# The first two heads' loads issued by ScalarE instead of SyncE, in an attention kernel with a routed feed-forward

**Profiler page.** One profiled execution on the slowest core, in us unless ns is written; L12 is line 12 of the kernel. 1 busy time (PEld: TensorE's weight loads), 2 busy tenths in 40 slices (PEclk: granted clock), 3 DMA queues, 4 the chain that ended last, 5 costly groups with the idle time before them and its releaser, 6 DMA issues. The chain is left out here.

```text
span 1483.9 us, 33763 instructions
## 1 busy us (share of the span) xinstructions
PE 1378.8 (93%) x13020; PEld 451.8 (30%) x13020; DVE 1224.0 (82%) x2624; ACT 1281.6 (86%) x1631; POOL 341.9 (23%) x421
## 2 busy tenths in 40 slices
PE   5886799999999999999999999999999999998998
PEld 3452122223222232222322322223222222232226
DVE  5887898888888888888888888888888888888803
ACT  5654599999999899999999999999999999997991
POOL 2774135200110031001110211001100310004761
PEclk9997599999999999999999999999999999999999
DMA  5453201211221122112111122112211211113443
GB/s 181 152 175 113 93 28 47 75 47 55 68 62 51 47 64 63 50 47 60 55 56 44 54 68 62 51 47 61 67 49 48 59 55 51 35 39 122 74 64 121
DMA packets 81214, 102.35 MB, mean 69 GB/s; under 512 B 24353, under 2 KB 64689, under 8 KB 80542
## 3 DMA queue, kind: packets, MB, share of 16 engines
q1 hardware_dynamic: 63180, 69.15, 14.1%
q0 software_dynamic: 13296, 27.35, 8.0%
q10 hardware_dynamic: 4578, 3.71, 0.9%
HBM read 69.84 MB, written 25.46 MB: 64 GB/s over the span
## 5 line engine op out<-in xcount | busy, mean ns | idle before, releaser
L1280 ACT ACTIVATE probs<-st_ps 128x1024 f32<-128x1024 f32 x1024 | 1016.0, 1035 | 16.8 <-PE st_ps L1494 6.7
L1307 DVE TENSOR_REDUCE chunk_max<-wide_ps 128x1 f32<-128x512 f32 x1234 | 819.2, 685 | 150.3 <-PE wide_ps L1484 142.0
L1509 PE MATMUL o_ps<-probs,vh 128*32 128x256 f32 x8192 | 656.3, 392 | 18.5 <-ACT o_acc L1266 18.4
L1494 PE MATMUL st_ps<-q_st,k_st 51*128 51x512 f16 x2048 | 633.6, 384 | 0.0
L1484 PE MATMUL wide_ps<-k_st,q_st 48*128 48x512 f16 x1234 | 436.7, 385 | 7.9 <-DVE chunk_max L1307 4.4
L1484 PE MATMUL wide_ps<-f_st,q_st 48*128 48x512 f16 x742 | 285.3, 385 | 16.5 <-DVE chunk_max L1307 11.4
L1246 ACT ACTIVATE apart_abs<-wide_ps 128x512 f32<-128x512 f32 x371 | 225.5, 608 | 82.2 <-PE wide_ps L1484 55.8
L1509 PEld LDWEIGHTS o_ps<-probs,vh 128*32 128x32 f32 x8192 | 161.4, 108 | 367.5 <-issue 316.8
L1313 DVE CUSTOM_DVE_ANT_0 fold_sum<-wide_ps,apart_abs 128x512 bf16<-128x512 f32 x371 | 252.3, 680 | 2.1 <-PE wide_ps L1484 2.0
L1484 PEld LDWEIGHTS wide_ps<-k_st,q_st 48*128 48x128 f16 x1234 | 110.9, 93 | 303.9 <-issue 208.5
L1184 POOL COPY vh<-v_sb 128x256 f32<-128x256 f32 x32 | 12.5, 397 | 766.4 <-ACT o_acc L1266 758.1
(11 more groups left out here) (150 smaller groups left out, 748.0 us busy)
## 6 DMA issues: line engine op xcount, KB each, us to landing
q_st<-qk_parts SPq DMA_DIRECT2D x192, 64.0 KB
k_st<-qk_parts SPq DMA_DIRECT2D x192, 64.0 KB
qk_parts<-parts SPq DMA_DIRECT2D x16, 512.0 KB, 3.4
ffn_sorted<-y_tile SPq DMA_DIRECT2D x40, 128.0 KB, 2.0
xn<-xn_sb SPq DMA_DIRECT2D x8, 512.0 KB, 3.1
o_t<-o_acc SPq DMA_DIRECT2D x128, 32.0 KB
rden_t<-rden SPq DMA_DIRECT2D x32, 128.0 KB, 2.7
v_sb<-in_L_attn_x_dram SPq DMA_DIRECT2D x4, 1024.0 KB, 10.4
```

Of the source, the lines that this page charges most:

```text
L1280: nc.scalar.activation(probs[kt % P_BUFS][:, half * (L // 2):(half + 1) * (L // 2)], st_ps[half][:], ACT.Exp, scale=scale).then_inc(exp_do ...
L1307: nc.vector.tensor_reduce(maxima[:, qt, j:j + 1], wide_ps[k % WIDE][:], AX_X, ALU.max).then_inc(wide_read, 1)
L1494: mm = nc.tensor.matmul(st_ps[half][:, c * 512:(c + 1) * 512].rearrange("p (c q) -> p c q", c=2), k_st[u][HALF:HALF + RA, kt * P:(kt + 1) ...
L1509: last = nc.tensor.matmul(o_ps[VW * c:VW * (c + 1), half * OQ:(half + 1) * OQ], vh[u][:, kt, :], probs[kt % P_BUFS][:, q:q + OQ], start=(k ...
```

**Starting point.**

| what | before |
|---|---|
| median time of three runs | 1486.17 us (1485.0 to 1486.28) |
| time of the profiled execution | 1485.69 us |
| span of the profiled execution | 1483.9 us |
| TensorE busy | 1378.8 us, 93% |
| ScalarE busy | 1281.6 us, 86% |
| VectorE busy | 1224.0 us, 82% |
| start of the first search on TensorE | 136.24 us from the span's start |
| first matmul of the second stage | 165.28 us |

**Reference program.**

```python
def reference(x, w_qkv, b_qkv, w_out, b_out, tile_sigs, W, b):   # x: 2 x 2048 x 256, f32
    xn = layernorm(x)
    # attention: 16 heads of 16, rope on q and k, softmax over 2048 keys
    q, k, v = split_heads(xn @ w_qkv + b_qkv)
    q, k = apply_rope(q), apply_rope(k)
    w = softmax(einsum('bhqd,bhkd->bhqk', q, k / sqrt(16)))
    attn = merge_heads(einsum('bhqk,bhkd->bhqd', w, v)) @ w_out + b_out
    # feed-forward: one of 8 weight tiles for each token
    idx = argmax(einsum('bsd,td->bst', xn, sign(tile_sigs)))
    ffn = (xn @ W[idx] + b[idx])
    return x + attn + ffn
```

**Change tried.** SyncE's loads at groups 5 and 6, and the wait ahead of them, are taken out. ScalarE issues the same 36 loads at the end of its own steps of groups 5 and 6: six, six, three and three in the four steps of each group, with the same wait in front of the first. The other loads of stacks, in the second stage, remain SyncE's.

```diff
--- before.py
+++ after.py
@@ -160,26 +160,31 @@
     return qt % 4 != 0
 
 
-def load_stacks(sp, parts_dram, fold_dram, q_st, k_st, f_st, signal, h, b):
-
-    def rows(dram, a, which, h, cols):
+def load_stack_part(engine, parts_dram, fold_dram, q_st, k_st, f_st, signal, h, b, first, r):
+
+    def rows(dram, a, which, cols):
         return dram[a, which * D:(which + 1) * D].rearrange("(e h d) n -> e h d n", e=2, h=H)[:, h, :, cols]
 
+    qa, ka = PAIRS[r]
+    to = slice(first + r * DH, first + (r + 1) * DH)
+    own = slice(b * L, (b + 1) * L)
+    engine.dma_start(q_st[to, :], rows(parts_dram, qa, 0, own)).then_inc(signal, 16)
+    engine.dma_start(k_st[to, :], rows(parts_dram, ka, 1, own)).then_inc(signal, 16)
+    if first == 0:
+        engine.dma_start(f_st[to, :], rows(fold_dram[:, :, b], ka, 0, slice(0, 2 * QCOLS))).then_inc(signal, 16)
+
+
+def load_stacks(engine, parts_dram, fold_dram, q_st, k_st, f_st, signal, h, b):
+
     for first in (0, HALF):
-        for r, (qa, ka) in enumerate(PAIRS):
-            to = slice(first + r * DH, first + (r + 1) * DH)
-            own = slice(b * L, (b + 1) * L)
-            sp.dma_start(q_st[to, :], rows(parts_dram, qa, 0, h, own)).then_inc(signal, 16)
-            sp.dma_start(k_st[to, :], rows(parts_dram, ka, 1, h, own)).then_inc(signal, 16)
-            if first == 0:
-                sp.dma_start(f_st[to, :], rows(fold_dram[:, :, b], ka, 0, h, slice(0, 2 * QCOLS))).then_inc(signal, 16)
-
-
-def load_high_folds(sp, fold2_dram, f_st, signal, h):
-
-    for r, (_, ka) in enumerate(PAIRS):
-        of = fold2_dram[ka].rearrange("(e h d) n -> e h d n", e=2, h=H)[:, h]
-        sp.dma_start(f_st[HALF + r * DH:HALF + (r + 1) * DH, :], of).then_inc(signal, 16)
+        for r in range(len(PAIRS)):
+            load_stack_part(engine, parts_dram, fold_dram, q_st, k_st, f_st, signal, h, b, first, r)
+
+
+def load_high_folds(engine, fold2_dram, f_st, signal, h, r):
+
+    of = fold2_dram[PAIRS[r][1]].rearrange("(e h d) n -> e h d n", e=2, h=H)[:, h]
+    engine.dma_start(f_st[HALF + r * DH:HALF + (r + 1) * DH, :], of).then_inc(signal, 16)
 
 
 def take_rden(dve, nc, slot, u, den, rden, o_moved, rden_done, rden_out):
@@ -430,17 +435,6 @@
                 if s % MB or not exists(i, s):
                     return
                 G, g = group(i, s), s // MB % 2
-                if G == GROUPS + 1:
-
-                    for k in range(2):
-                        sp.wait_ge(parts_out[k], 16 * PARTS * GROUPS // 2)
-                        sp.wait_ge(fold_out[k], 16 * PARTS * KD * GROUPS // 2)
-                if G - GROUPS - 1 in (0, 1):
-
-                    n = G - GROUPS - 1
-                    load_stacks(sp, parts_dram, fold_dram, q_st[n], k_st[n], f_st[n], stack_in[n], n, 0)
-                    load_high_folds(sp, fold2_dram, f_st[n], high_in[n], n)
-
                 if G + 1 < 2 * BODIES:
 
                     store_x(G + 1)
@@ -500,6 +494,20 @@
                     for table in (cos_sb, sin_sb):
                         last = nc.scalar.activation(table[:, a, own], table[:, 1, own], ACT.Copy, scale=qk_scale[:, a * KD:a * KD + 1])
                 last.then_inc(tables_scaled, 1)
+
+            def load_early(i, s):
+
+                n = group(i, s) - GROUPS - 1
+                if n not in (0, 1):
+                    return
+                if s % MB == n == 0:
+                    for k in range(2):
+                        act.wait_ge(parts_out[k], 16 * PARTS * GROUPS // 2)
+                        act.wait_ge(fold_out[k], 16 * PARTS * KD * GROUPS // 2)
+                for first, r in (((0, 0), (0, 1)), ((0, 2), (HALF, 0)), ((HALF, 1),), ((HALF, 2),))[s % MB]:
+                    load_stack_part(act, parts_dram, fold_dram, q_st[n], k_st[n], f_st[n], stack_in[n], n, 0, first, r)
+                    if first:
+                        load_high_folds(act, fold2_dram, f_st[n], high_in[n], n, r)
 
             def std_dev(i, s):
                 act.wait_ge(moments_done, group(i, s) + 1)
@@ -567,6 +575,8 @@
                         normalise_x(i, s + ahead * MB)
                 if s % MB == 1 and group(i, s) + 1 < GROUPS:
                     scale_tables(group(i, s) + 1)
+                if exists(i, s):
+                    load_early(i, s)
 
             def squares():
                 act.wait_ge(bias_in, 32)
```

**After the run.** Slower: a run takes 0.81% more time than it did.

| | before | after |
|---|---|---|
| median of six runs each | 1486.22 us (1485.0 to 1491.4) | 1498.97 us (1495.98 to 1503.62) |
| span of the profiled execution | 1483.9 us | 1498.5 us |
| first search on TensorE starts at | 136.24 us | 149.36 us |
| first matmul of the second stage | 165.28 us | 178.40 us |

The kernel became slower, by a ratio of 1.0081 (95% interval 1.0063 to 1.0099), 12.75 us between the medians. The prediction had 1492 us and a range up to 1498 us. Of the 14.6 us between the two profiled spans, 13.1 us are there when the first search starts, and they are still 13.1 us when the second stage starts: the loss lies in the first stage. The last 1.5 us come in behind it, where the two programs do the same work; what made them stays open.

The account below looks back on a forecast made before the run. It took the first stage, where ScalarE and VectorE step together, as the bound: 21 - 10 + 4 - 8.5 = about +6.5 us at the search's start, with nothing behind taking it back, giving 1492 us, range 1484 to 1498 us.

Parts of the forecast that it names:

- the hole: ScalarE's 8.48 us idle before 135.18 us, first stage, last group: waiting for a store SyncE issued behind eighteen loads.
- ScalarE and VectorE step together, so what holds ScalarE holds the stage: First stage: VectorE can't run ahead of a late ScalarE by more than about a step; the next stage awaits both.
- 36 issues of 0.59 us, 21 us, of which 10 us hidden: Loads on ScalarE, eight first-stage steps: 21 us of issues, 10 us hidden beside activations and in gaps waiting for VectorE.
- The wait for the folds of group 3: ScalarE, done at 92.6 us, waits for stores landing near 97.9 us: 5 us, perhaps 1 hidden, so plus 4.
- That hole should go: minus 8.5 us: End of first stage: moving the loads off SyncE removes ScalarE's idle wait for the late store, minus 8.5 us.
- Nothing for TensorE's clock: The forecast's sum for the first stage held no term for TensorE's granted clock.

**Why the prediction had the sign right and the size wrong.**

The main cause of the 12.75 us: every load that ScalarE issues, and the wait in front of them, stands in the stream in which ScalarE also does its part of the first stage (12.41 us in the sum below), and the removal of the loads from SyncE gave little back (1.0 us). ScalarE's time from its first cast in its first step of group 5 to its first activation of the first search, here called the stretch, was measured in four kernels: SyncE or ScalarE issues the loads, and they are full or cut to 64 columns, which keeps their number and takes nearly all of their traffic away.

| loads issued by | full loads | loads cut to 64 columns | what the traffic costs |
|---|---|---|---|
| SyncE | 46.40 us | 41.26 us | 5.14 us |
| ScalarE | 57.80 us | 53.67 us | 4.13 us |
| what ScalarE's issues and wait cost | | 12.41 us | |

Thus 12.41 us for the loads and the wait on ScalarE, less 5.14 - 4.13 = 1.01 us for the hole, is the 11.40 us by which the stretch grew. The medians point the same way: with small loads the kernel took 13.79 us more when ScalarE issued them than when SyncE did, with full loads 12.75 us more, which leaves 1.0 us for the hole, though either difference has an interval of some 3 us to both sides. Each stretch is that of one execution, and the 1.35 us between 11.40 and 12.75 us are not accounted for: in the profiled execution 1.7 us were lost to a lower granted clock before the change acts, but the executions behind the medians were not traced there.

Part of the 12.41 us came by way of TensorE. It waits for ScalarE's copies, and when it went on, its granted clock had fallen. TensorE's timeline where a group's projections begin, in the kernel before and then in the kernel after:

```profile
115.53 1.98 PE L860 MATMUL pair_ps<-xt_sb,wqk_sb 128*128 128x512 f32 x4 [1.51 <-ACT xt_sb L527]
117.35 1.05 PE L873 MATMUL pair_ps<-wvs_sb,xt_sb 128*128 128x264 f32 x4
```

```profile
112.92 3.78 PE L870 MATMUL pair_ps<-xt_sb,wqk_sb 128*128 128x512 f32 x4 [8.00 <-ACT xt_sb L535]
116.50 1.97 PE L883 MATMUL pair_ps<-wvs_sb,xt_sb 128*128 128x264 f32 x4
```

After 8.00 us without work the granted clock was 0.50, the lower of its two levels, from 110 to 118 us, and ScalarE then waited 2.65 us for TensorE's result. The same came about at 130.92 us, after 3.70 us without work (2.64 and 1.97 us). In the kernel before the clock was 1.00 from 90 to 130 us. Two such rounds, sixteen matmuls, took 5.47 us at the full clock. In the kernel after they took 2.7 us more in the one place and 1.7 us more in the other, 4.4 us together; with small loads on ScalarE the loss was 3.4 us and with small loads on SyncE 1.7 us. Had all of this counted in full, issues and wait would be 10.7 us, the slower clock 4.4 us and the hole 3.7 us instead of 1.0 us; this is an estimate, and how much of it counted is not shown.

- **ScalarE and VectorE step together, so what holds ScalarE holds the stage: right.** VectorE's wait for GpSimd's parts, which wait for ScalarE's casts, rose from 5.2 to 22.3 us.
- **36 issues of 0.59 us, 21 us, of which 10 us hidden: about right.** ScalarE's issues took 0.60 us each. With the loads made small and moved, together with the wait, two steps later, behind the landing of the folds, they cost 8.62 us where the prediction had 11; what TensorE's lower clock cost is in the 8.62 us. That the term was 2.4 us too large hid a part of the miss below.
- **The wait for the folds of group 3 (sums and differences of keys that SyncE stores), 5 us with 1 hidden: right.** It was 3.97 us in the trace; added alone to the kernel before it lengthened the stretch by 4.09 us, and moved behind the landing of the folds it gave 3.79 us back. The later hole did not absorb it, since SyncE's stores wait for ScalarE's results and came later too.
- **"That hole should go: minus 8.5 us": this step failed.** It was worth minus 1.0 us, or minus 3.7 us by the estimate above. One part of the miss: the hole's length is not its worth. With the loads on SyncE cut to 64 columns the hole was gone and the stretch was 5.14 us shorter, not 8.5, since VectorE and TensorE still had their last steps to end; TensorE's lower clock cost 1.7 us in that stretch (granted clock 0.90 from 116 to 127 us, where the kernel before had 1.00), so that the worth lies between 5.1 and 6.8 us. The greater part: the hole was not the work of SyncE's stream. The store was late because the loads' traffic was in its way, and that traffic is the same from either queue. With full loads on ScalarE a store of 512 KB landed 17.7 us after its issue; with small loads there, 3.3 us at most. And with small loads on SyncE all eighteen issues still stood ahead of the store, and ScalarE waited for no store.
- **Nothing for TensorE's clock: a missing term.** It is in the 12.41 us, with up to 4.4 us in the kernel after.

How the loads run, the DMA view shows, for five microseconds in which only loads run, first in the kernel before (115 to 120 us, SyncE's queue), then in the kernel after (105 to 110 us, ScalarE's queue); the columns of the queue's line are packets, MB and share of 16 engines:

```profile
DMA packets 80, 0.26 MB, mean 52 GB/s; under 512 B 8, under 2 KB 8, under 8 KB 80
...
q1 hardware_dynamic: 80, 0.26, 12.9%
```

```profile
DMA packets 82, 0.26 MB, mean 52 GB/s; under 512 B 9, under 2 KB 9, under 8 KB 82
...
q10 hardware_dynamic: 82, 0.26, 12.9%
```

12.9% of sixteen engines is the work of 2.1 engines, and it goes at 52 GB/s on either queue, where a store of parts alone ran at 341 GB/s (102 to 104 us of the kernel before). The two heads' stacks, 36 loads of 32 and 64 KB or 1.9 MB together, thus take some 37 us wherever they are issued (an estimate: 1.9 MB at 52 GB/s). That a store lands late because a share of it has to pass the few engines that carry the loads is inferred from the landing times; no run took the loads to more engines. The Trainium skill, page "DMA: Bandwidth & Descriptors", section "Why a DMA increments its semaphore by 16 and not by 1", says that a DMA is spread over the largest number of engines, up to 16, that divides the slowest dimension of both its access patterns. The loads' source here has a slowest dimension of two (the halves e of a head), and the 12.9% agree. The Trainium skill, on the same page, section "Issuing engines are not separate DMA queues", says that DMAs from all engines interleave on the same sixteen, and that issuing from several saves only the issuing time. The trace agrees: the issue time was saved on SyncE, which had it to spare, and paid on ScalarE, which had not.

With the measured terms the prediction's sum reads 8.6 + 3.8 - 1.0 = 11.4 us. It has to come out so, as the terms are differences of the same stretches; the medians' 1.0 us for the hole is the only check on it from outside.

**What to carry to other kernels.**

A DMA issue costs the engine that issues it: here 0.6 us each, 36 of them, of which 8.6 us were not hidden on an engine that works in step with others, TensorE's lower clock after its longer waits included. Before a wait for a store is put down to what the store's issuer did ahead of it, look at how long the store took from issue to landing and at what traffic ran beside it: here loads that filled 12.9% of the sixteen DMA engines' time stood beside late stores, whether the loads came from the stores' queue or from another. And an idle time is worth only what lies between it and the next thing that would have ended last: try it with the cause taken away before its length goes into a sum.

**What was not expected of the hardware.**

The zeros for the small loads were six writes of GpSimd from 16.35 to 25.2 us, in a stretch where GpSimd is otherwise idle. VectorE's instruction on 128x32 integers that started at 16.58 us took 8.66 us with them and 0.18 us without. VectorE's timeline with small loads on SyncE, and then the kernel before:

```profile
16.58 8.66 DVE L770 TENSOR_SCALAR bound_exp<-bound 128x32 int32<-128x32 int32 x1
16.68 8.57 DVE L771 TENSOR_SCALAR top_exp<-top_bound 128x2 int32<-128x2 int32 x1
25.29 0.16 DVE L773 CUSTOM_DVE_ANT_0 room<-top_exp 128x2 uint16<-128x2 uint16 x1
```

```profile
16.52 0.18 DVE L762 TENSOR_SCALAR bound_exp<-bound 128x32 int32<-128x32 int32 x1
```

It ended as the last of GpSimd's writes ended, and so did the next one; the instructions behind them had their usual length. With small loads on ScalarE the same two instructions took 8.75 and 8.67 us, so it was not a single case. That the writes held them up is read from this coincidence. Both are of one kind, TENSOR_SCALAR on integers, so which others would be held up stays open.
